# The routed feed-forward blocks: fp32 copy of the scaled, transposed rows made by VectorE instead of ScalarE

**Profiler page.** The page is one execution under the profiler, slowest core; times in us unless marked ns, Lnnn a source line. Parts: engine busy times, 40 slices in busy tenths (PEclk is TensorE's granted clock), DMA queues, the critical chain, the costliest instruction groups (busy, mean ns, idle before and its releaser), DMA issues.

```text
span 1563.8 us, 33759 instructions
## 1 busy us (share of the span) xinstructions
PE 1097.2 (70%) x11463; PEld 1041.7 (67%) x11463; DVE 1166.2 (75%) x2786; ACT 1118.9 (72%) x1842; POOL 838.8 (54%) x666
## 2 busy tenths in 40 slices
PE   4777877775855870246877777876776689999960
PEld 3676777774855870146766776766776689999960
DVE  4798888885763760779989999999999585655534
ACT  5576667747854870079989989899988378889940
POOL 1013556556777775201314177667677757777750
PEclk9889878887877995568888988988887789999985
DMA  7645495116656860831222222223221557788727
GB/s 262 238 161 175 160 260 175 56 48 185 186 176 191 261 186 26 247 121 69 96 69 84 96 81 101 92 91 99 89 93 57 178 178 239 247 295 272 247 108 268
DMA packets 126268, 244.95 MB, mean 157 GB/s; under 512 B 28680, under 2 KB 77077, under 8 KB 123025
## 3 DMA queue, kind: packets, MB, share of 16 engines
q1 hardware_dynamic: 108816, 207.08, 41.9%
q0 software_dynamic: 17280, 35.70, 6.5%
HBM read 190.46 MB, written 60.37 MB: 160 GB/s over the span
## 4 chain that ended last, share of the span: by engine, by line
DVE 23%; PE 16%; issue 11%; ACT 4%; DMA 3%; SPq 2%; POOL 0%; DVEq 0%; ACTq 0%; POOLq 0%
PE g_bp L558 7%; DVE g_late L1615 6%; ACT g_late L1847 3%; PE g_bp L1783 2%; DVE g_late L1626 2%; DVE g_parts L1632 2%; DMA g_late<-y_dram 2%; PE g_bp L548 1%; PE g_bp L549 1%; PE g_bp L550 1%; DVE g_early L1553 1%; PE g_misc L538 1%; DVE r_stats L226 1%; DVE g_early L1597 1%; DVE g_stats L1538 1%
## 5 line engine op out<-in xcount | busy, mean ns | idle before, releaser
L1847 ACT ACTIVATE g_late<-g_late,g_steep 128x1024 fp8e4<-128x1024 f32 x400 | 421.2, 1137 | 24.8 <-issue 19.7
L194 POOL DMA_INDIRECT xs_dram<-r_row,r_pos x256 | 317.9, 1242 | 127.5 <-issue 74.4
L490 POOL DMA_INDIRECT y_dram<-g_parts,g_early x142 | 153.0, 1078 | 61.7 <-issue 35.6
L1783 PE MATMUL g_bp<-g_late 128*128 128x102 bf16 x2048 | 127.2, 237 | 74.4 <-DVE g_late L1626 74.3
L1783 PEld LDWEIGHTS g_bp<-g_late 128*128 128x128 fp8e4 x2048 | 123.1, 115 | 79.9 <-issue 79.9
L1033 PE MATMUL attout<-V,late 128*128 128x129 f32 x1024 | 155.8, 316 | 26.8 <-DVE late L855 26.8
L1783 PE MATMUL g_bp<-g_early,g_late 128*128 128x102 bf16 x2048 | 119.9, 229 | 77.7 <-DVE g_late L1626 77.7
L1783 PEld LDWEIGHTS g_bp<-g_early,g_late 128*128 128x128 fp8e4 x2048 | 115.8, 110 | 84.6 <-issue 84.5
L490 POOL DMA_INDIRECT y_dram<-spare,early x142 | 142.6, 1004 | 48.4 <-issue 39.3
L1033 PEld LDWEIGHTS attout<-V,late 128*128 128x128 f32 x1024 | 147.1, 228 | 27.8 <-DVE late L855 27.8
L182 POOL TENSOR_TENSOR r_pwo<-r_pwi,r_pwc 128x16 f32<-128x16 f32 x16 | 50.9, 3180 | 149.8 <-DVE r_pwi L239 149.7
(11 more groups left out here) (300 smaller groups left out, 3169.9 us busy)
## 6 DMA issues: line engine op xcount, KB each, us to landing
early<-in_adj SPq DMA_DIRECT2D x64, 512.0 KB, 7.1
g_late<-rows_dram SPq DMA_DIRECT2D x64, 512.0 KB, 3.6
g_early<-pk_dram SPq DMA_DIRECT2D x45, 579.0 KB
early<-pk_dram SPq DMA_DIRECT2D x71, 322.0 KB
rest<-pk_dram SPq DMA_DIRECT2D x26, 579.0 KB
early<-xs_dram SPq DMA_DIRECT2D x71, 144.0 KB, 3.5
g_early<-xs_dram SPq DMA_DIRECT2D x71, 144.0 KB, 4.0
mask_dram<-mask SPq DMA_DIRECT2D x16, 512.0 KB, 3.9
```

The lines of the kernel that those rows point to most:

```text
L194: pool.indirect_dma_start(rows_d, bass.IndirectOffsetOnAxis(ap=pos[:, c % 2, k, t:t + 1], axis=0), row[:, c % RB, k, t, :], None, bounds_c ...
L490: pool.indirect_dma_start(y_d.rearrange("n k d -> (n k) d"), bass.IndirectOffsetOnAxis(ap=Xb[:, i % XB, r, D:D + 1].bitcast(U32), axis=0), ...
L1783: ins = pe.matmul(bp[h % 2][:, t // 4, (t % 4) * 6 * C:(t % 4 + 1) * 6 * C], near[:, k % 3, j, t * P:(t + 1) * P], G[s][:, j, h, :, :], st ...
L1847: ins = act.activation(near[:, k % 3, j, :], s_row[:, k % 3, :], ACT.Relu, scale=STEEP, bias=steep[:, s, j, h:h + 1], saturate=False)
```

**Timings so far.**

- median of 3 runs: 1564.79 us (1559.34 to 1564.98)
- profiled execution: 1565.53 us, span 1563.8 us
- busy, whole span: PE 1097.2 us (70%), DVE 1166.2 (75%), ACT 1118.9 (72%), POOL 838.8 (54%)
- the fp32 copy on ScalarE, layer 0: 71 instructions, median 557 ns, starting 361.3 to 576.2 us
- the fp32 copy on ScalarE, layer 1: 71 instructions, median 564 ns, starting 1238.2 to 1498.0 us

**Task.**

```python
# layer 0 (gamma, beta common to all experts)
xn = (x - mu) * jax.lax.rsqrt(var + EPS) * gamma + beta
top_vals, top_idx = jax.lax.top_k(xn @ Wr + br, 2); w = softmax(top_vals)
for e in range(8):
    h = jax.nn.gelu(xn @ W1[e] + b1[e], approximate=False)
    y = y + (h @ W2[e] + b2[e]) * w_full[..., e, None]
# layer 1 (ln_g, ln_b of each expert)
xe = xn[None] * ln_g[:, None] + ln_b[:, None]
h = jax.nn.gelu(xe @ W1 + b1, approximate=False)
y = h @ W2 + b2            # then the two selected experts, weighted
```

**Modification.** ScalarE no longer makes `XTf`. VectorE makes it from the same PSUM tile with one `tensor_scalar` (multiply by the scale, add the shift), right ahead of its subtraction. The semaphore that counted both copies is split in two, and the transposes wait for both. The change acts in both layers.

```diff
     def dve_blocks(dve, between):
         def split_x(i):
-            dve.wait_ge(s_XT, 2 * i + 2)
+            dve.wait_ge(s_XTh, i + 1)
+            dve.wait_ge(s_W[i % WB], 16 * (i // WB + 1))
+            dve.tensor_scalar(XTf[:, i % 2, :], xps, ex[i % WB][:, HB:HB + 1], ex[i % WB][:, HB + 1:HB + 2], ALU.mult, ALU.add).then_inc(s_XTf, 1)
+            dve.wait_ge(s_XTf, i + 1)
             wait(dve, s_h, (i - 3) * HB)
             dve.tensor_tensor(XTl[:, i % 4, :], XTf[:, i % 2, :], XTh[:, i % 4, :], ALU.subtract).then_inc(s_XTl, 1)
...
         def transpose_block(i):
             pe.wait_ge(s_X[i % XB], 16 * (i // XB + 1))
-            wait(pe, s_XT, 2 * i)
+            wait(pe, s_XTh, i)
+            wait(pe, s_XTf, i)
...
             wait(act, s_h, (i - 3) * HB)
-            act.activation(XTh[:, i % 4, :], xps, ACT.Identity, scale=scale, bias=bias).then_inc(s_XT, 1)
-            wait(act, s_XTl, i - 1)
-            act.activation(XTf[:, i % 2, :], xps, ACT.Identity, scale=scale, bias=bias).then_inc(s_XT, 1)
+            act.activation(XTh[:, i % 4, :], xps, ACT.Identity, scale=scale, bias=bias).then_inc(s_XTh, 1)
```

More of the change, by code:

```diff
@@ L452, in expert_blocks @@
     s_W = [S(f"W{i}") for i in range(WB)]
-    s_xp, s_XT, s_XTl, s_wh, s_wl = S("xp"), S("XT"), S("XTl"), S("wh"), S("wl")
+    s_xp, s_XTh, s_XTf, s_XTl, s_wh, s_wl = S("xp"), S("XTh"), S("XTf"), S("XTl"), S("wh"), S("wl")
     s_h, s_g, s_y, s_yt, s_ysc = S("h"), S("g"), S("y"), S("yt"), S("ysc")
```

**Predicted.** It took GpSimd to pace layer 0 and TensorE layer 1, so work moved between two other engines changes nothing noticeable: 1564.8 - 2 (TensorE's gaps) + 0.5 (beside the routing) = 1563 us, 8 in 10 between 1554 and 1572.

**After the run.** Change in run time: +0.72%.

The changed kernel takes 1573.57 us (median of 10 runs, 1570.74 to 1577.33), the kernel before 1562.82 us (10 runs of the same job, 1559.03 to 1564.98). The ratio is 1.0072, 95% interval 1.0059 to 1.0086: it is slower by 0.7%, some 11 us. The profiled executions (spans 1568.7 and 1563.8 us) lie closer together than the medians, so I compare stretches inside the spans.

What follows compares the result with a forecast made beforehand.

Steps and rivals of the forecast that it cites:

- tight but covered by the 12 result buffers: Beside the routing, 390 to 420 us, VectorE goes from 23.07 to about 28 us; result buffers cover it, 0.5 us allowed.
- the chain from transpose to XTl ... is no longer than before: In each block, the path from transpose to XTl takes 0.56 + 0.42 + 0.43 us, no longer than before.
- the pass: VectorE's added pass over 128x256 from PSUM, priced at 422 ns by its bias add: 142 x 0.42 = 60 us in all.
- 2 us to be won in TensorE's gaps: Layer 1: TensorE's gaps, 3 us between 1300 and 1350 us and some in the pipeline's filling, yield a gain of 2 us.
- layer 0 belongs to GpSimd: Layer 0: GpSimd's two indirect writes set the pace, about 2.5 us a block; removing ScalarE's copy shortens nothing.
- the steady blocks of layer 1 belong to TensorE: Layer 1: TensorE sets the pace, busy 50.00 of 50 us at full clock from 1400 us, 47.02 at 1300 us.
- The named way to a slower kernel: Routing in either layer: VectorE without slack, 5 us per 30 paid over some 40 us, 13 us, 1578 us; slower by over 0.5%: 0.15.

**Why the prediction was wrong.**

The prediction was no change, 1563 us within 1554 to 1572; measured were 1573.57. It read the steady parts of both layers rightly and failed at the stretch beside the routing.

- **The main cause.** In layer 1 the last batches' routing runs on VectorE between the first 21 blocks, and there TensorE comes to wait for it: in blocks 1 to 6, where VectorE had no room (9.42 and 9.35 us busy of 10 in the kernel before), and behind two routing tables, at block 7 and at blocks 18 to 20. From block 8 to 17 nothing was lost. The change did two things to that engine: 0.54 us more work for each block, and the release of the single PSUM tile of transposed rows put into its queue, where TensorE's transposes wait for it. With the whole change the stretch from first to last gate product of layer 1 (the instruction with which VectorE ends a block) took 264.38 us, against 254.05 and 253.08 in two traces of the kernel before, and all of that was there by block 20. Extra work of the same length on VectorE alone, with ScalarE still making the copy, took 259.73 us; the release alone, through a 0.06 us memset, 258.36 us. By medians these two kernels lost 10.2 and 8.6 us, which is more together than the 10.8 of the whole change, so both causes are shown and their shares only roughly known. The change in layer 1 alone took 264.41 us and 11.7 us more by the median. A part of the loss came by way of TensorE's clock: with the whole change the granted clock from 1330 to 1350 us was 0.83, where the kernel before had 1.00. An estimate puts that at some 2.8 us: from block 17 to 20 the changed kernel took 15.99 us, and a kernel with the copy moved from block 21 on alone, with the same wait of 3.3 us there but full clock, 13.18 us.
- **Failed: "tight but covered by the 12 result buffers", priced at 0.5 us.** The forecast saw VectorE go to about 28 of 30 us beside layer 0's routing, where it measured 22.83, since fewer instructions were done there (77 for 88), and let the buffers of results cover it. Those buffers lie behind VectorE's gate, between it and GpSimd; they save GpSimd from waiting, not TensorE. What TensorE needs of VectorE (the subtraction, the weights' low part, the output tile emptied by the bias add) has no 12 buffers. In layer 0 the engine behind them, GpSimd, was the pacer, and a lag of 9.0 us at block 14 was gone by block 70. In layer 1 it was TensorE, full from block 20 on at 3.43 us for each block, and what was lost before was never regained. The step was checked in layer 0, and its verdict carried over to layer 1, where the windows of before had VectorE at 9.42 and 9.35 us of 10 between 1260 and 1280 us.
- **Failed: "the chain from transpose to XTl ... is no longer than before".** True as a sum of durations and beside the point. The chain changed its owner: the tile that only ScalarE had to empty now also waits for VectorE's turn, and behind a routing table of 4.6 us that turn comes late. Between 1262 and 1350 us TensorE idled 10.5 us at five such transposes, 3.35 us at one of them, where the kernel before idled at none; some of it only took the place of other waits, as of the 2.24 us that the kernel before waited for the bias add behind the first table.
- **Mis-sized: the pass.** It was priced at 0.42 us by a bias add from PSUM of the same shape and took 0.539 to 0.543 us, over a quarter more; VectorE's busy time rose by 71.1 us (1237.3 - 1166.2), not 60.
- **Failed: 2 us to be won in TensorE's gaps.** VectorE did stop waiting for ScalarE, 27.5 us between 1300 and 1480 us, and ScalarE fell from 45.78 to 39.71 us of 50. Neither paced anything there; TensorE's gaps of layer 1 stood beside the routing, where VectorE was the cause.
- **Right: layer 0 belongs to GpSimd.** Its last result write starts at 614.4 us, before at 614.5. **Right: the steady blocks of layer 1 belong to TensorE.** The change made from block 24 of layer 1 on alone took 1563.89 us beside 1563.72.
- **The named way to a slower kernel** (no slack beside the routing, 5 us for each 30, 1578 us) had the engine and the place. It put the loss in both layers; all of what shows is in layer 1, and 4.3 to 5.3 us of its 10.3 to 11.3 are what the release alone cost there, which it did not have.

**What to carry to other kernels.**

Before work is moved to an engine, look at the stretch where that engine is fullest, in slices of about 10 us, and in every phase that runs the code: an engine with 28 of 50 us in the steady part can be full beside other work. Ask also which buffers the moved instruction releases: with one buffer the release takes its turn in the new engine's queue, and the longest run of other work in that queue becomes a stall of the producer. Here a lag counted where the pacer, TensorE, stood ahead of the buffers of results, and was forgiven where it, GpSimd, stood behind them; and where a change is to be placed, counting blocks against time in two traces shows the very blocks in which time was lost.

**What the runs showed of the hardware.**

A two-operand scale and shift with one value per partition, 128x256 fp32 from PSUM, took VectorE 539 to 543 ns, while an add of two tensors of that shape, one of them in PSUM, took 422 to 425. The Trainium skill, "VectorE: DVE Perf Modes", section on the TRN2 errata, has 120 cycles and one for each element at 0.96 GHz from PSUM, an estimate of 392 ns. Neither instruction agrees: the add lies 30 ns above it, and the pass over a third.

TensorE can pay for a stall after it has ended. In the changed kernel, behind the 3.35 us wait at the transposes, its first product's matmul lasts 0.56 us, at 1284.65 us, where it is 0.36 us in a full stretch, and the granted clock of 1280 to 1290 us is 0.83; between 1330 and 1340 us it is 0.76, where the kernel before had 1.00. The longer durations belong to the lower of the two levels, 1.2 in place of 2.4 GHz. The kernel before, after a wait of 2.24 us for the bias add, shows the same 0.56 us and 0.87 in that window, so the drop as such is no new thing. It doesn't follow every stall: with the copy moved from block 21 on alone, TensorE idled 3.29 us behind the second table, and the granted clock from 1330 to 1350 us was 1.00, where the changed kernel had 0.83 after 3.30 us. What made the difference is not shown.

A second tile for the transposed rows might take away the part of the loss that comes of the release, and half of the bank that holds the tile is unused. The Trainium skill, "PSUM — Partial Sum Buffer", section "PSUM bank collisions raise a hardware error", says that two engines on one bank collide even at disjoint columns, so the second tile would need a bank of its own, and all eight are in use. No run here shows it, and it wasn't tried.
